# Tile results of a mixture-of-experts layer: added to the stored output rows by the indirect transfers

## The chip, the core and the metric

The kernel runs on one core of a Trainium2 chip. The metric is the device time of one execution in microseconds (us). TensorE (PE) multiplies matrices, VectorE (DVE) and ScalarE (ACT) work on rows of 128 partitions, GpSimd (POOL) issues the indirect transfers here, and SyncE (SP) issues all the plain ones. Every engine works through its own list in order and waits on semaphores.

## The reference, cut to what matters

The input is 128 sequences of 64 tokens with 128 features, 8192 tokens in all. Two layers run: cross attention and a mixture of chosen tokens, then a decoder block and a mixture of experts. The change lies in the last of these, in which `x` (behind the decoder block) gets two addends, one of a shared expert pair and one of the routed experts. Routing picks 2 of 4 groups per token and then 4 of the 8 experts in them:

```python
x = hidden_states.reshape(-1, D)                       # normalised x, D = 128
topk_idx, tw = _route(x, router_w, bias)               # 2 of 4 groups, 4 experts, weights
combine = (one_hot(topk_idx, 16) * tw[..., None]).sum(1)
h = einsum('td,edf->etf', x, gate_w)
u = einsum('td,edf->etf', x, up_w)
y = einsum('etf,efd->etd', silu(h) * u, down_w)
routed = einsum('etd,te->td', y, combine)
sh = silu(x @ sh_gate_w) * (x @ sh_up_w) @ sh_down_w
return x_before + routed + sh
```

## The kernel before, in words

All phases keep the tokens' rows in `x_res`, in SBUF, as 16 groups of 512 tokens (4 blocks of 128). The change lies in `late_phase`, which has three stages one behind the other.

- **Feed-forward stage**, 16 groups (`relu_step`). Beside it SP loads the experts' weights, POOL and ACT split them and SP stores the split halves in DRAM (`parts`). The routing of the first half of the tokens is computed here as well, and `find_slots` writes, beside each token's features, its weights and for each expert group the number of its result row.
- **Shared stage**, 16 groups (`products`, `shared_rows`, and `add_shared` on DVE, which adds the shared experts' result to `x_res`). The rest of the routing is computed beside it. From here on POOL sends the tokens' rows to DRAM (`send`, tensors `sent0` and `sent1`), sorted by expert group: 128 indirect transfers of 128 rows, two for each block of tokens, as each token has two groups.
- **Tiles**, 38 of 512 rows (`NTT`), 19 for each half of the tokens (`FROM[1]` is 19). A tile holds rows of one expert group and runs its four experts. For each, SP loads the sorted rows, the group's split weights and the down weights two or three tiles ahead (`load_rows`, `load_weights`, `load_down`), PE does the products, ACT and DVE weigh the results into `acc`, one of three buffers. Then POOL's `give_back` stores the tile's 512 result rows in the DRAM tensor `done` by four indirect transfers of 128 rows. `done` has two places for each token, and rows of no token go behind them. SP's `load_rows(19)` waits until every row of the second half has been sent.

On POOL the two kinds of transfer take turns: in each of tiles 1 to 16 there are four of `give_back` (tile before) and then three of `send`, and behind those of tile 17 the last two sends. No tile behind that sends.

The results come back by groups of 512 tokens. `load_back` (SP) loads both result rows of each token, 512 KB, `add_back` (DVE) adds the two to `x_res` by two additions, and `store_rows` (SP) stores the group in `out`. The eight groups of the first half go between tiles 21 and 31 (`BACK_AT` is 21). The eight of the second half come behind the last tile, with three buffers for the loaded rows; two of them lie where the weights were loaded (`late_raw`), the third is `late_back`.

The names in the profile: `done`, `sent`, `parts` and `out` are DRAM tensors, L1350 is `give_back`, L1342 `send`, L1243 `load_back`, L1248 `store_rows`, L1232 `load_rows`, L1212 `load_weights`, L2042 `add_shared`, L2053 and L2055 the two additions of `add_back`, L1596 the turning of a tile's rows on PE (`turn_rows`), L1630 and L1644 PE's last step of a tile and of the shared experts.

Of the kernel before, what the change touches and what calls it, by code (L numbers as in the profile page):

```python
# [7 lines left out]
F32 = mybir.dt.float32  # L8
# [3 lines left out]
ALU = mybir.AluOpType  # L12
# [3 lines left out]
P = 128  # L16
# [19 lines left out]
for _n, _w in [("a0", ATTN_W), ("ident", P), ("headmask", 4), ("a1", ATTN_W), ("a2", ATTN_W),  # L36
# [4 lines left out]
               ("tileno", 32), ("four_ones", 4), ("treset4", 64), ("greset", 64),  # L41
# [910 lines left out]
RESULTS = 2 * NG * TOK  # L952


# [23 lines left out]
BACK_AT = FROM[1] + 2  # L978


def late_phase(nc, ps, C, x_res, xw, y_res, gate_in, up_in, down_in, sent, done, parts, out):
# [6 lines left out]
    with ExitStack() as ctx:  # L988
        def sb(name, shape, dt=F32):
# [66 lines left out]
        order = sb("order", [P, EG * CT])  # L1056
# [27 lines left out]
        WB, DB, XR, AB, BB = 3, 3, 2, 3, 3  # L1084
# [7 lines left out]
        behind = sb("behind", [P, NTT, TILES])  # L1092
        to_i = sb("to_i", [P, NTT, TILES], I32)
        acc = sb("acc", [P, AB, TILES, D])

        back = [t.rearrange("p (t j d) -> p t j d", t=TILES, j=2) for t in (
            raw[:, 0].rearrange("p a e n -> p (a e n)"), raw[:, 1].rearrange("p a e n -> p (a e n)"),
            sb("back2", [P, TILES * 2 * D])[:, :])]
# [37 lines left out]
        NS = 14  # L1136
# [14 lines left out]
        to_partly = sem("to_partly")  # L1151
# [10 lines left out]
        back_here = [sem(f"back_here{i}_") for i in range(BB)]  # L1162
        first_added = sem("first_added")
        both_added = sem("both_added")
# [24 lines left out]
        def _(sp):  # L1189
# [45 lines left out]
            def load_back(g):  # L1235
                if g in (CHUNKS[0][0], CHUNKS[1][0]):

                    last = FROM[1] - 1 if g == 0 else NTT - 1
                    for i in range(AB):
                        sp.wait_ge(returned[i], uses(last, i, AB, 16 * TILES))  # L1240
                if g >= BB:
                    sp.wait_ge(both_added, g - BB + 1)
                sp.dma_start(back[g % BB], done[2 * TOK * g:2 * TOK * (g + 1), :].rearrange("(t p j) d -> p t j d", p=P, j=2)  # L1243
                             ).then_inc(back_here[g % BB], 16)
# [35 lines left out]
            assert BACK_AT + 2 + CHUNKS[0][1] <= NTT  # L1280
            lo, hi = CHUNKS[1]
            for g in range(lo, lo + BB):
                load_back(g)
            for g in range(lo, hi):
                if g + BB < hi:
                    load_back(g + BB)
                store_rows(g)
            sp.wait_ge(out_stored, 16 * NG)

        @block.gpsimd  # L1290
        def _(pool):
# [609 lines left out]

# [917 lines left out]
```

## Time and profile before

| what | us |
|---|---|
| median of 3 runs | 1954.93 (1947.66 to 1955.56) |
| the profiled execution | 1951.97 |
| its span in the profile | 1950.2 |
| PE busy | 1775.5 (91%) |
| DVE busy | 1482.5 (76%) |
| ACT busy | 978.8 (50%) |
| POOL busy | 615.0 (32%) |

Of the span, the late phase takes about the last third: the shared stage ends at 1549, the tiles at 1916, and the rest is the return of the results. Busy shares are averages over stages with different limits, so the rows that count are those of a stage or of the chain of waits at its end. The profiled execution is 2.96 us under the median.

### The profile page before, as it was taken

The page shows a single profiled execution, that of the slowest core. Times are in us where ns is not written, and L with a number is a line of the kernel's source. Part 1 is how long each engine was busy: PE and PEld are TensorE (multiplying, and loading weights), DVE is VectorE, ACT ScalarE, POOL GpSimd, SP SyncE. Part 2 cuts the span into 40 slices and gives each one's busy share as a digit, 9 for nine tenths or more (in the row PEclk, how much of TensorE's full clock was granted, in tenths as well). Part 3 has the DMA queues.
Part 4 walks back from the last instruction along what each step waited for, and adds up shares of the span by engine and source line. Part 5 has one row for each costly group of instructions (what it writes and reads, how often), then busy time and mean ns, then how long its engine had stood idle before and what let it go on. Part 6 is the DMA issues. An engine that isn't in the chain of part 4 may idle for free. (4 is left out here: it accounts for less than half of the span.)

```text
span 1950.2 us, 48736 instructions
## 1 busy us (share of the span) xinstructions
PE 1775.5 (91%) x18012; PEld 1356.2 (70%) x18012; DVE 1482.5 (76%) x4059; ACT 978.8 (50%) x2040; POOL 615.0 (32%) x754
## 2 busy tenths in 40 slices
PE   7999998688887999999999999989979999999993
PEld 4666666577774666666667666657667788888883
DVE  5777777677744888888888888867968877768875
ACT  4666664466663555555555545445545344434441
POOL 1111111111101223322322222245674467644432
PEclk8999999899997999999999999989989999999997
DMA  3000000000001121112001001003012366657854
GB/s 146 23 32 22 32 22 1 1 1 1 1 1 47 63 76 50 62 64 73 23 23 32 22 22 32 1 30 109 13 37 72 117 223 223 218 179 262 262 184 146
DMA packets 71778, 143.52 MB, mean 74 GB/s; under 512 B 8944, under 2 KB 35952, under 8 KB 66032
## 3 DMA queue, kind: packets, MB, share of 16 engines
q1 hardware_dynamic: 60656, 122.37, 19.1%
q0 software_dynamic: 11008, 19.68, 2.9%
q8 instruction: 65, 1.06, 0.2%
q14 instruction: 49, 0.40, 0.1%
HBM read 93.96 MB, written 48.05 MB: 73 GB/s over the span
## 5 line engine op out<-in xcount | busy, mean ns | idle before, releaser
L555 DVE TENSOR_REDUCE mx<-ps 128x8 f32<-128x512 f32 x384 | 261.9, 682 | 160.7 <-PE ps L775 160.6
L446 ACT ACTIVATE ex<-ps 128x512 f32<-128x512 f32 x384 | 230.2, 599 | 261.7 <-PE ps L796 259.8
L796 PE MATMUL ps<-pack,sh 128*128 128x128 f32 x1536 | 251.0, 286 | 31.7 <-DVE sh L557 30.9
L557 DVE TENSOR_TENSOR sh<-ps,mx 128x512 f32<-128x512 f32 x384 | 265.4, 691 | 13.2
L812 PEld LDWEIGHTS ps<-vblk,ex 128*64 128x64 f32 x6144 | 212.6, 139 | 65.6 <-issue 65.6
L812 PE MATMUL ps<-vblk,ex 128*64 128x32 f32 x6144 | 255.5, 226 | 0.0
L796 PEld LDWEIGHTS ps<-pack,sh 128*128 128x128 f32 x1536 | 169.1, 142 | 123.6 <-issue 65.2
L1464 ACT ACTIVATE late_hT<-ps 128x512 f32<-128x512 f32 x184 | 110.2, 599 | 273.2 <-PE ps L1583 273.2
L775 PE MATMUL ps<-kblk,qd 32*64 32x256 f32 x3072 | 205.7, 383 | 1.4 <-issue 1.4
L1350 POOL DMA_INDIRECT done<-late_acc,late_to_i x152 | 147.1, 968 | 158.1 <-DVE late_acc L2035 120.9
L413 ACT ACTIVATE kblk<-ps,bkm,pack 128x512 f32<-128x512 f32 x192 | 139.0, 782 | 20.6 <-PE ps L740 20.6
L1342 POOL DMA_INDIRECT sent<-rows_in,late_slot_i x128 | 124.9, 976 | 75.1 <-DVE late_x_lo L1995 41.5
L775 PEld LDWEIGHTS ps<-kblk,qd 32*64 32x64 f32 x3072 | 108.1, 133 | 52.7 <-issue 7.0
L2035 DVE SCALAR_TENSOR_TENSOR late_acc<-ps,late_w,late_acc 128x128 f32<-128x128 f32 x456 | 128.2, 343 | 11.6 <-ACT late_acc L1475 10.7
L1581 PE MATMUL ps<-late_x_lo,late_wbuf 128*128 128x512 f32 x304 | 133.0, 437 | 1.4 <-DVE late_x_lo L1995 1.4
L2025 DVE TENSOR_TENSOR late_hT<-ps,late_hT 128x512 f32<-128x512 f32 x123 | 84.5, 687 | 50.7 <-PE ps L1583 46.9
L1583 PE MATMUL ps<-late_x_hi,late_wbuf 128*128 128x512 f32 x304 | 119.9, 394 | 0.0
L1582 PE MATMUL ps<-late_x_hi,late_wbuf 128*128 128x512 f32 x304 | 119.3, 393 | 0.0
L1630 PEld LDWEIGHTS ps<-late_down,late_hT 128*128 128x128 f32 x808 | 105.6, 191 | 8.3 <-issue 0.3
L348 POOL TENSOR_TENSOR zg<-z,pack 128x256 f32<-128x256 f32 x64 | 40.9, 640 | 216.6 <-DVE z L600 216.6
L1630 PE MATMUL ps<-late_down,late_hT 128*128 128x128 f32 x808 | 106.4, 275 | 0.1
L452 ACT ACTIVATE onT<-ps,pack 128x256 f32<-128x256 f32 x96 | 45.5, 474 | 105.9 <-PE ps L821 105.9
(317 smaller groups left out, 3437.1 us busy)
## 6 DMA issues: line engine op xcount, KB each, us to landing
late_wbuf<-parts SPq DMA_DIRECT2D x38, 1024.0 KB, 5.8
sent<-rows_in SPq DMA_DIRECT2D x24, 592.0 KB, 3.7
late_rows<-sent SPq DMA_DIRECT2D x38, 296.0 KB, 3.4
late_down<-in_down SPq DMA_DIRECT2D x38, 256.0 KB, 2.8
ctxT<-in_ctx SPq DMA_DIRECT2D x32, 256.0 KB, 2.8
late_raw<-done SPq DMA_DIRECT2D x11, 512.0 KB
sent<-rows_in SPq DMA_DIRECT2D x6, 888.0 KB, 5.1
x_res<-in_x SPq DMA_DIRECT2D x16, 256.0 KB, 2.9
```

The costliest lines, as they stand in the source:

```text
L413: last = nc.scalar.activation(kblk[:, s, :, j, :], by_batch(bank), ACT.Identity, bias=L.bkm[:, j:j + 1], scale=headmask[:, j:j + 1])
L446: nc.scalar.activation(ex[:, u % 2], UB[u % 4].rearrange("p (c n) -> p c n", n=P), ACT.Exp).then_inc(e_ready, 1)
L555: nc.vector.tensor_reduce(mx[:, u % 2], sc, AX.X, ALU.max).then_inc(max_done, 1)
L557: nc.vector.tensor_tensor(sh[:, u % 4].rearrange("p (h k) -> p h k", k=S), sc, mx[:, u % 2].unsqueeze(2).broadcast_to((P, HH, S)), ALU.sub ...
L775: last = nc.tensor.matmul(outs[w][64 * b:64 * b + 64, t * HQ * S:(t + 1) * HQ * S], qd[rows, s, n * S:(n + 1) * S], kblk[rows, s, n].rearr ...
L796: last = nc.tensor.transpose(UB[u % 4][:, c * P:(c + 1) * P], sh[:, u % 4, c * P:(c + 1) * P], ident)
L812: last = nc.tensor.matmul(OB[m][64 * b:64 * b + 64, col:col + 32], ex[:, u % 2, c, b * S:(b + 1) * S], vblk[:, s, 2 * (2 * m + t) + b, pai ...
L1342: nc.gpsimd.indirect_dma_start(sent[c], bass.IndirectOffsetOnAxis(slot_i[:, j, t:t + 1], 0), xw[:, t, :], None).then_inc(sent_off[c], 16)
L1350: nc.gpsimd.indirect_dma_start(done, bass.IndirectOffsetOnAxis(to_i[:, tile, t:t + 1], 0), acc[:, tile % AB, t, :], None).then_inc(returne ...
L1581: nc.tensor.matmul(out, hi, x_lo[:, n % 2], start=True, stop=False)
L1630: last = nc.tensor.matmul(YB[k % 2][:, t * D:(t + 1) * D], act_[job % 3][:, t * P:(t + 1) * P], down[:, tile % DB, e], start=True, stop=True)
L2035: last = V.scalar_tensor_tensor(acc[:, tile % AB, t], y[:, t], w5[:, tile % 3, t, e:e + 1], acc[:, tile % AB, t], ALU.mult, ALU.add)
```

## The change

The tensor `done` goes, and with it `load_back`, `add_back`, their buffer, the semaphores and the tokens' double result places. In their place:

- SP stores `x_res` with the shared result in `out` already in the shared stage. `store_rows(g)` now waits for `shared_added`, and the 16 stores stand ahead of and between the first loads of the tiles: ten ahead of the first weights (`STORED_W`), four ahead of the first rows (`STORED_R`), two behind them.
- `give_back` writes to `out` with `compute_op=ALU.add`: the transfer adds the 128 rows to those that lie there. Rows of no token get a number behind the output, and the transfer leaves them out by its bound (`bounds_check`, `oob_is_err=False`).
- Ahead of its four transfers `give_back` waits for those of the tile before to have landed (`returned`), as the same token can stand in both; the first waits for the 16 stores.
- A token's result number needs no count of its groups any more: `find_slots` loses the scan `order` (L1904), and `own_weights` one of two small operations.
- SP ends with a wait for the last three tiles' transfers.

```diff
             def store_rows(g):
-                sp.wait_ge(both_added, g + 1)
+                sp.wait_ge(shared_added, g + 1)
...
             for i in (0, 1):
                 sp.wait_ge(parts_stored[i], 32)
+            for g in range(STORED_W):
+                store_rows(g)
             for tile in range(WB):
                 load_weights(tile)
             for tile in range(DB):
                 load_down(tile)
+            for g in range(STORED_W, STORED_R):
+                store_rows(g)
             for tile in range(XR):
                 load_rows(tile)
+            for g in range(STORED_R, NG):
+                store_rows(g)
...
-                if 0 <= tile - BACK_AT < CHUNKS[0][1]:
-                    load_back(tile - BACK_AT)
-                if 0 <= tile - BACK_AT - 2 < CHUNKS[0][1]:
-                    store_rows(tile - BACK_AT - 2)
...
-            sp.wait_ge(out_stored, 16 * NG)
+            for i in range(AB):
+                sp.wait_ge(returned[i], uses(NTT - 1, i, AB, 16 * TILES))
...
                 pool.wait_ge(weighed, GE * (tile + 1))
                 pool.wait_ge(to_ready, tile + 1)
+                if tile == 0:
+                    pool.wait_ge(out_stored, 16 * NG)
+                else:
+                    pool.wait_ge(returned[(tile - 1) % AB], uses(tile - 1, (tile - 1) % AB, AB, 16 * TILES))
                 for t in range(TILES):
-                    nc.gpsimd.indirect_dma_start(done, bass.IndirectOffsetOnAxis(to_i[:, tile, t:t + 1], 0),
-                                                 acc[:, tile % AB, t, :], None).then_inc(returned[tile % AB], 16)
+                    nc.gpsimd.indirect_dma_start(out, bass.IndirectOffsetOnAxis(to_i[:, tile, t:t + 1], 0),
+                                                 acc[:, tile % AB, t, :], None, bounds_check=NG * TOK - 1, oob_is_err=False,
+                                                 compute_op=ALU.add).then_inc(returned[tile % AB], 16)
...
-                V.tensor_tensor_scan(order[:, 0:ng], C["greset"][:, 0:ng], chosen, 0.0, ALU.mult, ALU.add
-                                     ).then_inc(placing, 1)
...
-                if 0 <= tile - BACK_AT - 1 < CHUNKS[0][1]:
-                    add_back(tile - BACK_AT - 1)
...
-            for g in range(*CHUNKS[1]):
-                add_back(g)
```

At the end of SP's list stood, behind the last load of the tiles (a wait can carry the name of an earlier phase's semaphore that had the same number):

```order
L1219 DMA late_down<-in_down 128x512
L1243 DMA late_back2<-done 128x4x256 [waits late_returned2_,late_both_added,late_returned1_,late_returned0_]
L1243 DMA late_raw<-done 128x4x256 [waits late_both_added] x2
L1243 DMA late_back2<-done 128x4x256 [waits late_both_added]
L1248 DMA out<-x_res 128x4x128 [waits late_both_added]
L1243 DMA late_raw<-done 128x4x256 [waits late_both_added]
L1248 DMA out<-x_res 128x4x128 [waits late_both_added]
```

and now stands, with nothing behind it:

```order
L1205 TENSOR_LOAD late_tid_i [waits late_y_ready]
L1205 ISA x2
L1206 ISA
L1206 DMA late_down<-in_down 128x512
L985 UNCONDITIONAL_BRANCH [waits late_returned2_,late_returned1_,late_returned0_]
```

The whole return of the second half is gone from the list. On POOL, around the last sends (`sent1`), the order before was, four transfers of a tile's results and then the sends:

```order
L1350 DMA done<-late_acc,late_to_i 35840x128 [waits a0_later_set,late_weighed]
L1350 DMA done<-late_acc,late_to_i 35840x128 x3
L1342 DMA sent1<-rows_in,late_slot_i 16896x148 x3
L1350 DMA done<-late_acc,late_to_i 35840x128 [waits a0_later_set,late_weighed]
L1350 DMA done<-late_acc,late_to_i 35840x128 x3
L1342 DMA sent1<-rows_in,late_slot_i 16896x148 x2
```

and now is:

```order
L1328 DMA out<-late_acc,late_to_i 8192x128 [waits late_returned2_,a0_consts_set,late_weighed]
L1328 DMA out<-late_acc,late_to_i 8192x128 x3
L1314 DMA sent1<-rows_in,late_slot_i 16896x148 x3
L1328 DMA out<-late_acc,late_to_i 8192x128 [waits late_returned0_,a0_consts_set,late_weighed]
L1328 DMA out<-late_acc,late_to_i 8192x128 x3
L1314 DMA sent1<-rows_in,late_slot_i 16896x148 x2
```

Nothing moved there, but each group of four has the wait for the landing of the group before, and the sends stand behind that wait. The built program also has one register move ahead of each of these transfers, for the bound, which the lists leave out. At the start of the tiles' loads on SP stands now, where the weights' load (L1198) stood first before:

```order
L1225 DMA out<-x_res 128x4x128 [waits late_shared_added,a0_stats_done,a0_vblk_set]
L1225 DMA out<-x_res 128x4x128 [waits late_shared_added] x9
L1198 TENSOR_LOAD late_tid_i [waits a0_rstd2]
L1198 ISA x2
L1199 ISA
L1199 DMA late_wbuf<-parts 128x2048
```

The tiles' first weights stand behind ten stores, each with its own wait.

## Rows read from the trace of the kernel before

**Rows 1.** Chain that ended last, its end; columns: start us, us, what.
```profile
1920.81 0.95 POOL done L1350
...
1924.60 2.23 DMA done<-late_acc,late_to_i
1926.89 0.38 SPq L1243
...
1945.85 0.69 DVE x_res L2055
```

**Rows 2.** Stretches at the end; engines' busy us (x instructions), PEclk, DMA share, GB/s.
```profile
1948.00:1948.50 0.50, 0.00 (x0) 0.00 (x0) 0.00 (x0) 0.00 (x0) 0.00 (x0) 0.50 0.82 239
1948.50:1949.00 0.50, 0.00 (x0) 0.00 (x0) 0.00 (x0) 0.00 (x0) 0.00 (x0) 0.50 0.00 0
```

**Rows 3.** Stretches of the tiles: PE, PEld, DVE, ACT, POOL, then as above.
```profile
1565.00:1715.00 150.00, 150.00 (x947) 133.93 (x945) 114.47 (x331) 61.41 (x142) 106.20 (x111) 1.00 0.68 215
1732.00:1916.00 184.00, 184.00 (x1155) 164.26 (x1154) 147.90 (x416) 74.73 (x174) 76.07 (x78) 1.00 0.68 222
```

**Rows 4.** POOL in order of time; start us, us, instruction [idle before <-releaser].
```profile
1658.97 0.96 POOL L1350 DMA_INDIRECT done<-late_acc,late_to_i  x1 [1.00 <-DVE late_acc L2035]
...
1662.77 0.95 POOL L1350 DMA_INDIRECT done<-late_acc,late_to_i  x1 [0.30 <-issue]
...
1666.56 0.96 POOL L1342 DMA_INDIRECT sent<-rows_in,late_slot_i  x1 [0.30 <-issue]
1668.51 0.96 POOL L1350 DMA_INDIRECT done<-late_acc,late_to_i  x1 [0.99 <-DVE late_acc L2035]
...
1716.53 0.96 POOL L1350 DMA_INDIRECT done<-late_acc,late_to_i  x1 [1.29 <-DVE late_acc L2035]
...
1722.86 0.96 POOL L1342 DMA_INDIRECT sent<-rows_in,late_slot_i  x1 [0.30 <-issue]
```

**Rows 5.** The chain in order of time where tile 19 starts.
```profile
1722.86 2.38 DMA sent<-rows_in,late_slot_i
...
1726.02 2.81 DMA late_rows<-sent
```

**Rows 6.** PE in order of time, the turning of tile 19's rows.
```profile
1728.96 0.30 PE L1596 MATMUL ps<-pack,late_rows 128*128 128x128 f32 x1 [4.62 <-DMA late_rows<-sent]
```

**Rows 7.** POOL's two kinds of transfer by line: ns min/median/max; landing of L1342.
```profile
L1350 POOL DMA_INDIRECT done<-late_acc,late_to_i x152: 953/960/1137, 1563.5 to 1924.6; - x152
...
L1342 POOL DMA_INDIRECT sent<-rows_in,late_slot_i x128: 957/963/1235, 1394.5 to 1722.9; - x128
...
DMA to landing us min/median/max: 2.3/2.4/6.5
```

**Rows 8.** POOL in order of time, the last tile but one's last transfer.
```profile
1917.29 0.96 POOL L1350 DMA_INDIRECT done<-late_acc,late_to_i  x1 [0.30 <-issue]
```

**Rows 9.** DVE in order of time: `add_shared` of groups 9 and 13.
```profile
1518.12 0.68 DVE L2042 TENSOR_TENSOR x_res<-ps,x_res 128x512 f32<-128x512 f32 x1
...
1540.47 0.68 DVE L2042 TENSOR_TENSOR x_res<-ps,x_res 128x512 f32<-128x512 f32 x1
```

**Rows 10.** SP in order of time: the loads of the first two tiles' rows.
```profile
1530.84 1.43 SPq L1232 DMA_DIRECT2D late_rows<-sent  x2
```

**Rows 11.** The chain where the first tile starts: tile 0's rows turned.
```profile
1547.68 0.45 PE ps L1596 x4
```

**Rows 12.** DMA issues by line: KB each, median us from issue to landing.
```profile
late_wbuf<-parts SPq DMA_DIRECT2D x38, 1024.0 KB, 5.8
...
late_rows<-sent SPq DMA_DIRECT2D x38, 296.0 KB, 3.4
...
out<-x_res SPq DMA_DIRECT2D x16, 256.0 KB, 4.5
```

**Rows 13.** Two lines: the removed scan on DVE; a register move, here on SP.
```profile
L1904 DVE TENSOR_TENSOR_SCAN late_order<-pack,late_gin x4: 256/268/278, 1387.0 to 1535.1; 128x64 f32<-128x64 f32 x4
...
L1232 SPq MOVE late_rows<-sent x38: 29/29/37, 1530.8 to 1885.6; - x38
```

More of the change, by code:

```diff
@@ L976, with late_phase @@
 SEND_AT, SENDS_R, SENDS_S, SENDS_0, SENDS_1 = 10, 4, 3, 6, 3
-BACK_AT = FROM[1] + 2
-def late_phase(nc, ps, C, x_res, xw, y_res, gate_in, up_in, down_in, sent, done, parts, out):
+STORED_W, STORED_R = 10, NG - 2
+def late_phase(nc, ps, C, x_res, xw, y_res, gate_in, up_in, down_in, sent, parts, out):
     F = 4
@@ L1135, in late_phase @@
         counts_read = sem("counts_read")
-        NS = 14
+        NS = 13
         placing = sem("placing")
@@ L1233, in load_rows @@
                              ).then_inc(rows_loaded[tile % XR], 16)
[L1235 to L1244, printed above, removed]
             def store_rows(g):
-                sp.wait_ge(both_added, g + 1)
+                sp.wait_ge(shared_added, g + 1)
                 sp.dma_start(out[g * TOK:(g + 1) * TOK, :].rearrange("(t p) d -> p t d", p=P), rows_of(x_res, g)
@@ L1903, in find_slots @@
                     dve.wait_ge(placing, before(0))
-                V.tensor_tensor_scan(order[:, 0:ng], C["greset"][:, 0:ng], chosen, 0.0, ALU.mult, ALU.add
-                                     ).then_inc(placing, 1)
-                dve.wait_ge(placing, before(1))
                 dve.wait_ge(yT_ready, hi)
                 dve.wait_ge(summed, hi)
-                V.tensor_tensor(to, by_tile(order), C["result"][:, tiles].unsqueeze(2).broadcast_to((P, n, EG)), ALU.add
-                                ).then_inc(placing, 1)
+                V.tensor_copy(to, C["result"][:, tiles].unsqueeze(2).broadcast_to((P, n, EG))).then_inc(placing, 1)
                 dve.wait_ge(counts_read, b + 1)
                 V.tensor_copy(by_group(total_s), by_tile(total_t).rearrange("p t g -> p g t")).then_inc(placing, 1)
-                dve.wait_ge(placing, before(3))
+                dve.wait_ge(placing, before(2))
                 V.tensor_tensor_scan(upto[:, 0:ng], C[f"treset{hi - lo}"], total_s[:, 0:ng], 0.0, ALU.mult, ALU.add
                                      ).then_inc(placing, 1)
+                dve.wait_ge(placing, before(3))
+                V.tensor_tensor(by_group(pos), by_group(upto), by_group(total_s), ALU.subtract).then_inc(placing, 1)
                 dve.wait_ge(placing, before(4))
-                V.tensor_tensor(by_group(pos), by_group(upto), by_group(total_s), ALU.subtract).then_inc(placing, 1)
-                dve.wait_ge(placing, before(5))
                 if lo == CHUNKS[c][0]:
@@ L2012, in own_weights @@
                 dve.wait_ge(w5_ready, tile + 1)
-                result = w5[:, tile % 3, :, GE]
-                V.tensor_scalar(behind[:, tile, :], result, float(RESULTS), float(TOK * tile), ALU.is_ge, ALU.mult
-                                ).then_inc(to_partly, 1)
-                dve.wait_ge(to_partly, tile + 1)
-                V.tensor_tensor(to_i[:, tile, :], behind[:, tile, :], result, ALU.add).then_inc(to_ready, 1)
+                V.tensor_copy(to_i[:, tile, :], w5[:, tile % 3, :, GE]).then_inc(to_ready, 1)
             def product(k):
@@ L2047, in need @@
                 return old // SH + 1 if old < SH * NG else NG + old - SH * NG + 1
-            def add_back(g):
-                xs = rows_of(x_res, g)
-                dve.wait_ge(back_here[g % BB], uses(g, g % BB, BB))
-                dve.wait_ge(shared_added, NG)
-                V.tensor_tensor(xs, xs, back[g % BB][:, :, 0], ALU.add).then_inc(first_added, 1)
-                dve.wait_ge(first_added, g + 1)
-                V.tensor_tensor(xs, xs, back[g % BB][:, :, 1], ALU.add).then_inc(both_added, 1)
             bias_parts()
@@ L2736, in build @@
         attention_phase(nc, ps, C, x_res, y_res, x_in, ctx_in, key_mask, (1, 2), sent=sent, empty=xw[:, 0:TILES])
-        done = nc.dram_tensor("done", (RESULTS + NTT * TOK, D), F32, kind="Internal").ap()
         parts = nc.dram_tensor("parts", (EG, P, 4 * GE * D), F32, kind="Internal").ap()
-        late_phase(nc, ps, C, x_res, xw, y_res, gate_in, up_in, down_in, sent, done, parts, out)
+        late_phase(nc, ps, C, x_res, xw, y_res, gate_in, up_in, down_in, sent, parts, out)
 def kernel(**inputs):
@@ L2795 @@
         put(f"treset{hi - lo}", np.broadcast_to(np.arange(EG * n) % n > 0, (P, EG * n)))
-    put("greset", np.broadcast_to(np.arange(64) % EG > 0, (P, 64)))
-    put("result", 2 * (P * np.arange(NG * TILES)[None] + row[:, None]) - 1)
-    put("spare", RESULTS + TILES * row[:, None] + np.arange(TILES)[None])
+    put("result", P * np.arange(NG * TILES)[None] + row[:, None])
+    put("spare", NG * TOK + TILES * row[:, None] + np.arange(TILES)[None])
     put("glowmask", np.broadcast_to(np.tril(np.ones((4, 4)), -1).reshape(1, -1), (P, 16)))
```

38 lines of the change are left out of this document (10 added, 28 removed).

## The prediction, as put on record before the run

> **What bounds the kernel now.** I read the chain of waits from its end first. The last tile's four result transfers end it: the last one starts at 1924.60 and lands 2.23 us later, at 1926.83. Behind that PE has nothing left; SP loads result rows, DVE adds them, SP stores, and DVE's last addition ends at 1946.54 [rows 1]. The DMA engines still move data until 1948.5 and then nothing, so 1.7 us of the 1950.2 are closing work [rows 2]. From 1926.83 to 1948.5, 21.7 us are nothing but the return of the second half.
>
> Second, the stretches of the tiles: in both, PE is busy for all of the stretch (150.00 of 150.00, 184.00 of 184.00 us) at full clock [rows 3]. PE sets the pace of a tile there, and DVE, ACT and the return of the first half lie beside it.
>
> Third, POOL in order of time, as all that is new happens there. A tile's period is 9.54 us (1658.97 to 1668.51). In it POOL issues four result transfers and three sends, each 0.96 us with 0.30 between. The last send ends at 1667.52, and the next tile's transfer starts 0.99 later, 0.30 of which is the usual distance: POOL has 0.69 us to spare in a tile [rows 4]. It matters because of one place: the rows of tile 19 can be loaded only when the last send has landed. That send stands behind tile 16's four result transfers (1716.53 to 1721.28) [rows 4], lands 2.38 us after its start, then comes the load of 2.81 [rows 5], and PE has waited 4.62 us when the rows are there [rows 6]. So POOL is not the bound of the tiles, but it is 0.69 us a tile away from it, and every us by which it is late with the last send is a us of PE.
>
> **The change part by part.**
>
> *The return of the second half goes:* 21.7 us, all on the path, as nothing else runs. What stays behind the last landing is SP's wait and the closing 1.7 us. This is the one large term.
>
> *The return of the first half goes from the tiles' stretch:* eight groups of two additions, 0.69 us each [rows 1], 11 us of DVE, and their loads and stores. PE is busy throughout [rows 3], so I count nothing.
>
> *A transfer that adds has to read its destination too.* No row shows one. Its landing is at least as long as the plain one (2.23 us) [rows 1], and I bound it above by a second pass of the longest plain one of the chain, another 2.38 [rows 5]. I take 1.0 more, under the middle, as the same 64 KB pass and only the reading in DRAM is added. It is on the path once, behind the last tile: +1.0.
>
> *Its issue on POOL.* Each has one register move more; a move on SP's list takes 0.03 us [rows 13]. Beyond that, the rows shown are plain: 0.96 us both for rows of 512 bytes and for rows of 592 [rows 7], so bytes cost nothing there, and the rows that are now left out should gain nothing. What could cost is the listing of the destination a second time, as a source. Bounds: 0.03 if it costs nothing, 0.99 (0.96 again) if the listing doubles. I take 0.13, near the lower bound, because the only rows that differ in what is listed do not differ in time. Four are 0.52 a tile, inside the 0.69 to spare. On the path they stand twice: behind tile 16's results ahead of the last sends, and at the end, 0.5 each: +1.0.
>
> *The wait for the tile before* (`returned`). Queued behind it on POOL are four transfers and three sends, and behind the last sends SP's load and PE. From the start of a tile's last result transfer (1662.77) to the first of the next tile (1668.51) are 5.74 us [rows 4]; with 2.23 + 1.0 it is over 2.5 us early. At the end the distance is shorter, as no sends lie between: tile 36's last transfer starts at 1917.29 [rows 8], would land at 1920.5, and tile 37's first starts at 1920.81 [rows 1]. Hidden by 0.3; at the upper bound of the landing (4.61) it costs 1.1.
>
> *The stores move ahead.* On SP the first weights now wait for group 9's `add_shared`, which ends at 1518.80 [rows 9]; three loads of 5.8 us to landing [rows 12] are there long before tile 0 needs them near 1549. The first rows wait for group 13's, which ends at 1541.15 [rows 9], instead of starting at 1530.84 [rows 10]. With a store and the reading of a register ahead (two such loads span 1.43 us, 1.1 apart [rows 10]) I put that load at 1542.5 and its landing, 3.4 later [rows 12], at 1545.9; PE turns those rows at 1547.68 [rows 11]. Hidden by 1.8 us; if the store ahead slows the load by more, up to 1 us is lost. The last stores, 4.5 us to landing [rows 12], are there around 1554, and the first result transfer starts at 1563.5 [rows 7].
>
> *The scan in `find_slots`:* four of 0.27 us [rows 13]; 1.1 us of gain at most, nothing taken.
>
> The sum: -21.7 + 1.0 + 1.0 = -19.7. The profiled execution took 1951.97, so 1932.3. It is 2.96 under the median of the runs, so against the median: 1954.93 - 19.7 = 1935.2, and I say 1935. The case's own range: with nothing for the landing, 0.03 an issue (0.2 in all) and the scan's gain -22.6, which is 1929.4 on the profiled execution; with the landing at its upper bound (2.4 and the wait's 1.1), 0.17 an issue (1.4 in all, all that the spare time holds) and 1 us for the first rows, -15.8, or 1939.1 on the median. 1929 to 1940.
>
> **The rivals.** Let d be the time by which each result transfer's issue grows. Up to 0.17 the spare time takes it. Beyond, POOL falls behind by 4d - 0.69 in each of the 16 periods between tile 0's transfers and tile 16's, the last sends are late by that sum, and PE waits for tile 19's rows. With 4d ahead of the last sends and 4d at the end, the change is 16 x (4d - 0.69) + 8d - 20.7.
>
> *Part of the gain is lost on POOL* (d from 0.17 to 0.44): at 0.30 it is 8.2 + 2.4 - 20.7 = -10.1, 1944.8. For it: 0.69 a tile is little. Against it: the equal issue times of both kinds [rows 7].
>
> *Slower: POOL becomes the bound of the first 19 tiles.* It decides from d = 0.44, an issue of 1.40 instead of 0.96. The mechanism is the second listing: if what POOL does for each row is done twice for the half that reads, then d is up to 0.99, and 16 x 3.27 + 7.9 - 20.7 = +39.5, 1994; halfway, at 0.65, +15.1, 1970. For it: 152 such transfers, at 1.26 us apart, are a cost in the number of rows and not in the bytes [rows 7]. Against it: no row shows that the read half is the one that takes the 0.96.
> The Trainium skill speaks for this rival: "Collectives: The Full Stack", section "The bandwidth ceiling: the fold count and why AG ≠ RS ≠ AR", says that an add inside the DMA needs two source reads and so two read descriptors for each piece where a copy needs one. No run here shows it yet; by that rule with POOL writing the lists one after the other the time would be the 1994 above, and with both halves written side by side somewhere under it.
>
> *The wait for the tile before becomes the pace.* If a landing takes X us from the start of the transfer, POOL is late by X - 5.74 a tile; it pays back the whole gain at X = 6.6 (16 x 0.86 + 4.4 + 3.1 = 21.3), and at 8 it is 36 + 5.8 + 4.5 - 21.7 = +24.6, 1980. For it: one landing of 6.5 among the sends [rows 7]. Against it: their median is 2.4, beside the same loads.
>
> **How the numbers follow.** Chances: the forecast 0.57; part of the gain lost 0.16; POOL the bound 0.19; the wait the pace 0.08. A measurement here can tell about 0.5% (9.8 us) from no change: faster is under 1945.2, slower is over 1964.7. Faster: 0.57 and 0.07 of the second case (d under 0.30), 0.64. Within: the other 0.09 of it and 0.06 of the third (d under 0.57), 0.15. Slower: 0.13 and 0.08, 0.21. The range goes down to 1928, a little under the case's own end, and up to 1970, d = 0.65; above that lie 0.08 of the third case and the 0.08 of the fourth, and 0.02 lie below.
>
> **What would show it.** In the profile of the changed kernel: nothing of DVE or SP between the last tile's transfers and the end, and under 5 us from the start of the last transfer to the span's end, else the first term is wrong. Result transfers on POOL of 1.0 to 1.1 us, and idle time ahead of each tile's first that DVE still ends; if POOL shows no idle time in tiles 1 to 16, it is the bound. PE's wait ahead of tile 19 between 4.6 and 6 us; each us above is POOL's lag. A wait of POOL that a DMA ends in the tiles means the fourth case. PE's wait ahead of tile 0's rows must not grow by more than 1 us. I am wrong above all if the issue of an adding transfer is longer than 1.13 us.

## The result, and the profile after

The changed kernel is slower. Its median is 1988.98 us (nine runs, 1981.62 to 1996.55) beside 1949.83 us for the kernel before (ten runs, 1943.61 to 1955.56): a ratio of 1.0203, 95% interval 1.0182 to 1.0224. The forecast was 1935 with a range up to 1970. The profiled execution took 1986.29 us, its span is 1984.5, so 34.3 more than the span of before.

First the page of the changed kernel: busy time, the software queue (packets, MB, share), and POOL's two kinds of transfer (L1328 is now `give_back`, L1314 `send`; behind the count busy us and mean ns).

```profile
span 1984.5 us, 48780 instructions
...
q0 software_dynamic: 28032, 18.13, 5.9%
...
L1328 POOL DMA_INDIRECT out<-late_acc,late_to_i x152 | 237.8, 1564 | 124.0 <-issue 43.9
...
L1314 POOL DMA_INDIRECT sent<-rows_in,late_slot_i x128 | 125.7, 982 | 74.3 <-DVE late_x_lo L1969 40.7
```

An issue of `give_back` takes 1.56 us where it took 0.96 [rows 7]; a plain `send` takes what it took. The same line by itself adds who waited for these transfers and how long they took to land.

```profile
L1328 POOL DMA_INDIRECT out<-late_acc,late_to_i x152: 1552/1555/1626, 1559.4 to 1976.8; - x152
...
  POOL out L1328: 43.2, 16
  ACT late_acc L1454: 27.0, 12
...
DMA to landing us min/median/max: 2.7/4.0/6.5
```

The next tile's transfers on POOL waited 43.2 us for a landing, and ACT another 27.0 for a free `acc`. In order of time (columns as in [rows 4]), POOL in the first 19 tiles:

```profile
1722.95 1.62 POOL L1328 DMA_INDIRECT out<-late_acc,late_to_i  x1 [0.30 <-issue]
...
1728.62 1.55 POOL L1328 DMA_INDIRECT out<-late_acc,late_to_i  x1 [0.30 <-issue]
1730.47 0.99 POOL L1314 DMA_INDIRECT sent<-rows_in,late_slot_i  x1 [0.30 <-issue]
...
1734.32 1.61 POOL L1328 DMA_INDIRECT out<-late_acc,late_to_i  x1 [0.30 <-issue]
...
1754.48 0.98 POOL L1314 DMA_INDIRECT sent<-rows_in,late_slot_i  x1 [0.31 <-issue]
```

A tile's period is 11.37 us (1722.95 to 1734.32) instead of 9.54 [rows 4], and POOL has nothing but the usual 0.30 between its instructions, here and in most of the first 16 periods: it is the bound. The first transfer of tile 0 starts at 1559.4 (before: 1563.5), the last send at 1754.5 (before: 1722.9) [rows 4, 7], which is 35.7 us more between the two. PE pays for it where tile 19's rows are turned:

```profile
1760.43 1.08 PE L1575 MATMUL ps<-pack,late_rows 128*128 128x128 f32 x4 [23.73 <-DMA late_rows<-sent]
```

It waited 23.73 us there (before 4.62 [rows 6]), 19.1 more. Inside the first 19 tiles it also waits 13.0 us for ACT, before the change not at all (columns: us in total, times, longest):

```profile
PE ps L1609 <- ACT late_acc L1454: 13.0, 9, 2.6
```

ACT weighs the results into `acc` and has no free one of its three buffers while POOL is late. With some 4 us that no row names, the first 19 tiles take 36 us more on PE; tile 0 began 4.6 us earlier than in the trace of before, so tile 19 starts 31.5 later. The stretches show the loss; columns as in [rows 3].

```profile
1549.00:1715.00 166.00, 154.54 (x951) 135.42 (x950) 111.13 (x314) 62.35 (x144) 125.91 (x96) 0.99 0.77 192
...
1765.00:1950.00 185.00, 183.56 (x1145) 162.88 (x1145) 134.84 (x377) 73.75 (x171) 111.61 (x72) 1.00 0.71 178
1979.50:1984.00 4.50, 0.00 (x0) 0.00 (x0) 0.00 (x0) 0.00 (x0) 0.00 (x0) 0.50 0.00 0
```

PE misses 11.5 us of 166 in the first stretch. In the second it is nearly all busy, and yet from the turning of tile 19's rows to tile 37's first transfer are 210.8 us (1760.43 to 1971.18) instead of 191.9 (1728.96 to 1920.81) [rows 1, 6], 18.9 more. PE's own part of that is small: its last product ends 195.0 us behind that turning instead of 190.3, 4.7 more, 3.0 of it waiting for ACT again. The other 14.2 are POOL's, which falls behind PE tile by tile, as far as the three buffers let it. PE is done 15.8 us ahead of tile 37's first transfer; before the change it was 1.6 (PE's last products and that transfer, after; then PE's before, the transfer is in [rows 1]):

```profile
1954.26 1.13 PE L1609 MATMUL ps<-late_down,late_hT 128*128 128x128 f32 x8
```

```profile
1971.18 1.55 POOL L1328 DMA_INDIRECT out<-late_acc,late_to_i  x1 [2.00 <-DMA out<-late_acc,late_to_i]
```

```profile
1918.08 1.13 PE L1630 MATMUL ps<-late_down,late_hT 128*128 128x128 f32 x8
```

So the busy share of PE does not show this loss; POOL's list does. No sends stand in it any more, and it waits (first the timeline, then the chain of waits at the same place: start us, us, what):

```profile
1938.54 1.55 POOL L1328 DMA_INDIRECT out<-late_acc,late_to_i  x1 [0.30 <-issue]
1942.67 1.55 POOL L1328 DMA_INDIRECT out<-late_acc,late_to_i  x1 [2.58 <-DMA out<-late_acc,late_to_i]
...
1948.25 1.55 POOL L1328 DMA_INDIRECT out<-late_acc,late_to_i  x1 [0.30 <-issue]
1952.43 1.55 POOL L1328 DMA_INDIRECT out<-late_acc,late_to_i  x1 [2.63 <-DMA out<-late_acc,late_to_i]
```

```profile
1938.54 3.28 DMA out<-late_acc,late_to_i
1941.82 0.02 issue
1941.84 0.04 POOLq L1326
...
1942.67 0.33 POOL out L1328
```

From the start of a tile's last transfer to the first of the next are 4.13 us: 3.28 until it has landed and 0.85 until POOL has issued again. With three more issues of 1.86 us that is a period of at least 9.71, over PE's 9.54, and in the mean 10.33 (206.6 us for the 20 from tile 17's first transfer to tile 37's; before 188.0), as many landings are longer.

At the end the return is gone as announced. The last transfer starts at 1976.76, lands 2.70 later, and then nothing moves for the 5.0 us to the span's end (before: 23.4 behind the last landing). Of these 5.0, SP waits 3.9 at the barrier that ends the stage (first SP's waits after the change, then before):

```profile
SPq L1260 <- DMA out<-late_acc,late_to_i: 51.8, 1, 51.8
SPq L985 <- PEq L985: 3.9, 1, 3.9
```

```profile
SPq L988 <- PEq L988: 0.2, 1, 0.2
```

The balance against before: +31.5 until tile 19 starts, +18.9 in tiles 19 to 37, +1.8 for the last tile's four issues, +0.5 for the last landing, -18.3 behind it: +34.4, the 34.3 of the two spans but for rounding.

### The profile page after: what moved, and what is told of

It reads as the page before. It is cut to its first block and busy times, and to the rows that moved or that the text cites. A ratio compares the mean times of both kernels' runs of the same rounds, so it can differ in the third digit from the quotient of the medians.

```text
span 1984.5 us, 48780 instructions
## 1 busy us (share of the span) xinstructions
PE 1778.5 (90%) x18012; PEld 1355.7 (68%) x18012; DVE 1454.3 (73%) x3985; ACT 977.5 (49%) x2040; POOL 705.5 (36%) x754
## 3 DMA queue, kind: packets, MB, share of 16 engines
q0 software_dynamic: 28032, 18.13, 5.9%
## 5 line engine op out<-in xcount | busy, mean ns | idle before, releaser
L1328 POOL DMA_INDIRECT out<-late_acc,late_to_i x152 | 237.8, 1564 | 124.0 <-issue 43.9
L1314 POOL DMA_INDIRECT sent<-rows_in,late_slot_i x128 | 125.7, 982 | 74.3 <-DVE late_x_lo L1969 40.7
```

What stands on the lines that cost most here:

```text
L1314: nc.gpsimd.indirect_dma_start(sent[c], bass.IndirectOffsetOnAxis(slot_i[:, j, t:t + 1], 0), xw[:, t, :], None).then_inc(sent_off[c], 16)
L1328: nc.gpsimd.indirect_dma_start(out, bass.IndirectOffsetOnAxis(to_i[:, tile, t:t + 1], 0), acc[:, tile % AB, t, :], None, bounds_check=NG * ...
```

## The experiments

The theory (A): the adding makes the issue long; in the first 19 tiles POOL's list is the pace and its lag ends at tile 19; in the second 19 the wait for the landing is the pace (A2). The rivals: the bound on the row number makes the issue long (B), the wait costs nothing of its own (C), the wait costs everything (D).

**The adding taken out.**

```diff
-                                                 acc[:, tile % AB, t, :], None, bounds_check=NG * TOK - 1, oob_is_err=False,
-                                                 compute_op=ALU.add).then_inc(returned[tile % AB], 16)
+                                                 acc[:, tile % AB, t, :], None, bounds_check=NG * TOK - 1, oob_is_err=False).then_inc(returned[tile % AB], 16)
```

> The changed kernel with the adding taken out of the result transfers: they write their rows over the output's rows, so the sums are not formed (each stored row is overwritten by a result row). The early stores, the bound on the row number and the wait for the tile before stay. Theory A (the adding makes the issue on POOL long, 1.56 instead of 0.96 us): issues of 0.96 to 0.99, landing near 2.3, no lag on POOL in the first 19 tiles (PE waits under 6 us for tile 19's rows), no wait for a landing in the second 19; the time is that of before less the return at the end, 1949.8 - 21.7, plus some 3 us for the longer closing: 1930 to 1934. Rival B (the bound on the row number makes the issue long): issues of 1.56 stay, PE waits some 24 us for tile 19's rows, but landings of 2.3 no longer pace the second half: about 1965.

1934.66 us, ratio 0.9917 (0.9887 to 0.9946), 0.7 above the range. The page:

```profile
q0 software_dynamic: 11008, 18.12, 2.7%
...
L1328 POOL DMA_INDIRECT out<-late_acc,late_to_i x152 | 149.8, 986 | 159.2 <-DVE late_acc L2003 60.0
```

The issue is back at 0.98 us, so the bound and its register move cost about 0.02 and the adding 0.57. Theory B is out. PE waits 6.6 us at tile 19, a little over the 6 expected. One miss: POOL still waited 59.3 us for landings, which I had expected gone; the longest of these waits is 5.97 us, so by this profile plain landings too can be far over 2.3. They cost nothing there, as PE is busy for 170.00 of the 170 us from 1730 to 1900. The packets fit as well: (28032 - 11008) / 152 is 112 more for each adding transfer.

**The bound taken out, the adding kept.**

```diff
+            for g in range(NG + 1):
+                sp.dma_start(sums[g * TOK:(g + 1) * TOK, :], x_in[g % NG * TOK:(g % NG + 1) * TOK, :]).then_inc(out_stored, 16)
             for i, array in enumerate((gate_in, up_in, down_in)):
...
-                    nc.gpsimd.indirect_dma_start(out, bass.IndirectOffsetOnAxis(to_i[:, tile, t:t + 1], 0),
-                                                 acc[:, tile % AB, t, :], None, bounds_check=NG * TOK - 1, oob_is_err=False,
-                                                 compute_op=ALU.add).then_inc(returned[tile % AB], 16)
+                    nc.gpsimd.indirect_dma_start(sums, bass.IndirectOffsetOnAxis(to_i[:, tile, t:t + 1], 0),
+                                                 acc[:, tile % AB, t, :], None, compute_op=ALU.add).then_inc(returned[tile % AB], 16)
```

> The changed kernel with the adding but without the bound on the row number: the transfers add into a tensor of their own, 512 rows longer than the output, which is filled early by a copy from DRAM to DRAM; the output gets the early stores alone (the routed experts' part is missing from it). Theory A: issues stay at 1.56 us, landing at 2.7 or more, and the time stays within 0.5% of the changed kernel, 1979 to 1999. Rival B: issues fall to 0.96 to 1.0 and the time falls to about 1935.

2000.21 us (four runs), ratio 1.0262 (1.0201 to 1.0323), 1.2 above the range, and issues of 1.555 us, as with the bound. From the first transfer to the last send are 195.1 us, as in the changed kernel. It starts its first transfer 7.8 us later (1567.22), behind the copies that now stand ahead of SP's loads; that would account for most of the 11 us, though no run takes it apart.

**Plain transfers, POOL delayed.** Against e1_plain:

```diff
+                    if TILES * tile + t:
+                        pool.wait_ge(idled, TILES * tile + t)
+                    nc.gpsimd.tensor_tensor(idle[:, :], C["pack"][:, 0:256], C["pack"][:, 0:256], ALU.add).then_inc(idled, 1)
                     nc.gpsimd.indirect_dma_start(out, bass.IndirectOffsetOnAxis(to_i[:, tile, t:t + 1], 0),
```

> The kernel of e1_plain (no sums formed) with a POOL addition of 256 columns, some 0.64 us, ahead of each of the 152 plain result transfers: POOL loses time, while the transfers and their landing stay plain. Theory A1 (POOL's lost time in the first 19 tiles reaches PE at tile 19 one for one): each transfer comes 0.7 to 0.8 us later on POOL, 4 of them less 0.69 is 2.1 to 2.5 us a tile, over 16 tiles 34 to 40 us, all of it before tile 19's rows; in the second half landings of 2.3 us stay hidden, so it is e1_plain plus 36 to 44, about 1970 to 1976. Rival: if POOL's lost time is hidden (ACT's or DVE's work or SP's loads set the pace of the first half) the time stays within 10 us of e1_plain.

1962.56 us, 27.9 more than e1_plain and not the 36 to 44 expected. The addition took part of the usual pause's place, so the delay was smaller than I had put it:

```profile
1604.32 1.01 POOL L1333 DMA_INDIRECT out<-late_acc,late_to_i  x1 [0.17 <-issue]
1605.33 0.64 POOL L1332 TENSOR_TENSOR late_idle<-pack 128x256 f32<-128x256 f32 x1
1606.14 1.00 POOL L1333 DMA_INDIRECT out<-late_acc,late_to_i  x1 [0.17 <-issue]
```

The transfers come 1.81 us apart instead of 1.295, so the delay is 0.515 each. PE waits 23.6 us for tile 19's rows, as in the changed kernel, with no adding at all. The prediction's arithmetic with the spare time of e1_plain (0.69 less 4 x 0.03 for its own longer spacing) gives 16 x (4 x 0.515 - 0.57) + 8 x 0.515 = 28.0. The same with the adding's spacing (1.86, so 0.565) gives 1934.7 + 31.6 = 1966: POOL's lag alone explains that much, and 23 us of the changed kernel are not in it.

**Two tensors by turns, so that a tile waits for the tile two before.**

```diff
+            for g in range(NG):
+                sp.dma_start(sums[g * TOK:(g + 1) * TOK, :], x_in[g * TOK:(g + 1) * TOK, :]).then_inc(out_stored, 16)
...
-                    pool.wait_ge(out_stored, 16 * NG)
-                else:
-
-                    pool.wait_ge(returned[(tile - 1) % AB], uses(tile - 1, (tile - 1) % AB, AB, 16 * TILES))
+                    pool.wait_ge(out_stored, 16 * 2 * NG)
+                elif tile >= 2:
+
+                    pool.wait_ge(returned[(tile - 2) % AB], uses(tile - 2, (tile - 2) % AB, AB, 16 * TILES))
                 for t in range(TILES):
-                    nc.gpsimd.indirect_dma_start(out, bass.IndirectOffsetOnAxis(to_i[:, tile, t:t + 1], 0),
+                    nc.gpsimd.indirect_dma_start((out, sums)[tile % 2], bass.IndirectOffsetOnAxis(to_i[:, tile, t:t + 1], 0),
```

> The changed kernel with the tiles adding by turns into two tensors, even tiles into the output and odd tiles into a second one (filled early by a copy from DRAM to DRAM, and not added to the output, which lacks half of the routed experts' part): each tile waits for the tile two before instead of the one before. Issues, bound and adding stay. Theory A2 (in the first 19 tiles POOL's issues are the pace, in the second 19 the wait for the landing of the tile before): the first half stays as in the changed kernel (PE waits some 23 us at tile 19), the period in the second half goes from 10.33 back to 9.4 to 9.6 us, 15 to 19 us less: about 1970 to 1974. Rival C (POOL's longer issues are the pace of both halves, the wait only fills what is left): the time stays within 5 us of the changed kernel. Rival D (the wait is what costs in both halves): 40 us or more less, under 1950.

1968.99 us, ratio 1.0091 (1.0054 to 1.0127), beside 1.0203: 20 us less than the changed kernel and 1.0 under the range, with issues and packets as there. POOL in the second half now waits for DVE's results and for no landing:

```profile
1870.82 1.56 POOL L1330 DMA_INDIRECT out<-late_acc,late_to_i  x1 [2.43 <-DVE late_acc L2006]
...
1880.34 1.55 POOL L1330 DMA_INDIRECT sums<-late_acc,late_to_i  x1 [2.38 <-DVE late_acc L2006]
```

The period is 9.52. From tile 17's first transfer to tile 37's are 188.1 us instead of 206.6, as many as before the change (188.0). Tile 37's first transfer comes 2.2 us behind PE's last product instead of 15.8. The first half gives 4.4 more (190.6 instead of 195.1 from the first transfer to the last send); PE still waits 23.7 us at tile 19. The copies, which stand ahead of SP's loads, are a likely reason that tile 0 starts 6.3 us later here (1549.15 instead of 1542.89); from there to the last transfer are 22.8 us less than in the changed kernel. That is A2, and the 1969 is near the 1966 of POOL's lag alone. C and D are both out.

**One send less beside each of the first tiles.**

```diff
-SEND_AT, SENDS_R, SENDS_S, SENDS_0, SENDS_1 = 10, 4, 3, 6, 3
+SEND_AT, SENDS_R, SENDS_S, SENDS_0, SENDS_1 = 10, 4, 4, 6, 2
```

> The changed kernel with one send more ahead of each group in the shared experts' stage (4 instead of 3) and so two instead of three sends beside each of the first 19 tiles; the computation is whole. Theory A1 (POOL's list is the pace of the first 19 tiles): a tile takes POOL 4 x 1.86 + 2 x 1.27 = 10.0 instead of 11.3 us, 0.5 over PE's 9.54, so PE waits some 5 to 12 us instead of 24 for tile 19's rows and the time falls by 14 to 22 us, to 1967 to 1975. Rival: were the landings or the loads the pace there, the time would stay within 5 us of the changed kernel.

1985.51 us, ratio 1.0168 (1.0146 to 1.0190): 3.5 us under the changed kernel's median, and the rival's row. The list did get shorter, in six of the first 16 tiles to a period of 10.1 us. But the others took 10.5 to 11.7 and one 13.7, and in six of these ten POOL now waits for a landing that had stood hidden behind the third send. The page, for the whole run:

```profile
L1328 POOL DMA_INDIRECT out<-late_acc,late_to_i x152 | 237.7, 1564 | 140.0 <-DMA out<-late_acc,late_to_i 63.2
```

Of these 63.2 us (changed kernel 43.2), 8.2 lie in the first 18 tiles, where the changed kernel has 1.0; the rest is the second half. From the first transfer to the last send are 183.9 us instead of 195.1, so 11 of the 14 to 22 came. PE still waited 21.4 us for tile 19's rows; most of the 11 came off its waits for a free `acc` inside the tiles, 6.7 instead of 13.0 us. In the first half too the list and the landing lie close behind each other, and shortening one alone uncovers the other. The 11 did not reach the end: the second half took 213.1 us from tile 17's first transfer to tile 37's instead of 206.6. As e10_last_store below, whose tiles are those of the changed kernel, took 213.8 there, the waits of this half differ by 7 us between runs, and which part of that is the edit's stays open.

**What an issue is made of.** The changed kernel and e1_plain with half the rows in each transfer (the half-row edit is the same in both):

```diff
-                    nc.gpsimd.indirect_dma_start(out, bass.IndirectOffsetOnAxis(to_i[:, tile, t:t + 1], 0),
-                                                 acc[:, tile % AB, t, :], None, bounds_check=NG * TOK - 1, oob_is_err=False,
+                    nc.gpsimd.indirect_dma_start(out, bass.IndirectOffsetOnAxis(to_i[0:64, tile, t:t + 1], 0),
+                                                 acc[0:64, tile % AB, t, :], None, bounds_check=NG * TOK - 1, oob_is_err=False,
```

> The changed kernel with 64 instead of 128 rows in each result transfer (the other half of the results is left out). Theory A (the issue is paid row by row): 0.8 to 0.95 us an issue instead of 1.56, no lag on POOL in the first half, landings shorter by up to 1 us, about 1932 to 1940. Rival E (a fixed second step for each adding instruction): 1.3 to 1.56 an issue, 1955 to 1985.

> The kernel of e1_plain (no sums formed) with 64 instead of 128 rows in each result transfer, half of the results left out. It says what part of the 0.6 us that adding costs is paid by the row: with adding, 64 rows took 1.40 and 128 rows 1.56 us, so 0.16 for 64 rows. Theory H (adding costs a fixed step): 0.78 to 0.86 an issue here, some 0.6 under the adding one of 64 rows. Rival I (plain issues have no part by the row, and the part by the row is what adding brings): 0.95 to 0.98, so 0.43 for the fixed step and the rest by the row. Time within 10 us of e1_plain.

The lines of `give_back`, adding first, then plain:

```profile
L1328 POOL DMA_INDIRECT out<-late_acc,late_to_i x152: 1394/1402/1491, 1557.2 to 1946.2; - x152
```

```profile
L1328 POOL DMA_INDIRECT out<-late_acc,late_to_i x152: 903/907/931, 1555.1 to 1917.1; - x152
```

With adding, "paid row by row" (A) missed and the fixed step (E) hit. Without, the 0.907 lies between the two ranges, 0.78 to 0.86 (H) and 0.95 to 0.98 (I), so neither hit: both parts grow. 64 rows less save 0.15 us with adding (1.555 to 1.402) and 0.08 without (0.983 to 0.907). By the line through these two points an adding issue is 1.25 us and 2.4 ns a row, a plain one 0.83 us and 1.2 ns a row; of the 0.57 that adding costs, 0.42 are a fixed step. The single times were 1958.39 and 1929.41 us.

**When SP sees the last landing.**

```diff
                 sp.wait_ge(returned[i], uses(NTT - 1, i, AB, 16 * TILES))
+            sp.dma_start(parts[0, :, 0:D], x_res[:, 0, :]).then_inc(out_stored, 16)
+            sp.wait_ge(out_stored, 16 * (NG + 1))
```

> The changed kernel with one more store of 64 KB by SP behind its last wait for the result transfers, and a wait for it. It shows when SP sees the last landing. Theory F (SP sees it within 1 us, and the rest of the 5.0 us without any transfer is the program's own end): the store starts within 1.5 us of the last result transfer's landing, and the span grows by 1 to 4 us. Rival G (the semaphore of the last software transfer comes some 3 us late): the store starts over 3 us behind the last packet of the result transfers.

```profile
1986.32 1.55 POOL L1330 DMA_INDIRECT out<-late_acc,late_to_i  x1 [0.30 <-issue]
1989.06 0.36 SPq L1261 DMA_DIRECT2D parts<-x_res  x1
```

The store starts 2.74 us behind the start of the last transfer, whose landing takes 2.7: SP sees it at once (F). The single time was 1995.93, within the changed kernel's own runs, so it can't tell whether the span grew by the 1 to 4 us expected. From the landing to the span's end are 5.1 us with the store and its wait, and 5.0 without them: the store fits into a time in which SP waits anyway. The rest of the 5.0 us lies in the barrier behind it. That POOL, the only engine that has just worked, comes to it late is what I take from the 0.2 us of before, where POOL had been done for over 20 us; no run shows it directly.

**The change in the second half alone.**

```diff
+                if 0 <= tile - 1 < NG - CHUNKS[1][0]:
+                    store_early(CHUNKS[1][0] + tile - 1)
...
+                if tile == FROM[1]:
+                    pool.wait_ge(early_stored, 16 * (NG - CHUNKS[1][0]))
+                elif tile > FROM[1]:
+                    pool.wait_ge(returned[(tile - 1) % AB], uses(tile - 1, (tile - 1) % AB, AB, 16 * TILES))
...
+                    if tile < FROM[1]:
+                        nc.gpsimd.indirect_dma_start(done, bass.IndirectOffsetOnAxis(to_i[:, tile, t:t + 1], 0),
+                                                     acc[:, tile % AB, t, :], None).then_inc(returned[tile % AB], 16)
+                    else:
+                        nc.gpsimd.indirect_dma_start(out, bass.IndirectOffsetOnAxis(to_i[:, tile, t:t + 1], 0),
+                                                     acc[:, tile % AB, t, :], None, bounds_check=NG * TOK - 1, oob_is_err=False,
+                                                     compute_op=ALU.add).then_inc(returned[tile % AB], 16)
```

> The kernel before with the change made in the second half alone: the first 19 tiles write their rows plainly and are returned by loads and additions as before; groups 8 to 15 are stored early, and tiles 19 to 37 add onto the output's rows, each behind the landing of the tile before. Theory A2 (in the second 19 tiles the wait for the landing is the pace): PE waits 4 to 6 us for tile 19's rows as before, the period of the second half is 10.1 to 10.4 instead of 9.4 to 9.55 us, 17 to 19 us in all, and the end gives back 16 (18.4 less 2.3 of landing): 1947 to 1954, within 0.5% of the kernel before. Rival C (POOL's longer issues alone cost, and they fit into the second half, where no sends are): 1931 to 1936.

1964.12 us, ratio 1.0069 (1.0045 to 1.0093). PE's wait at tile 19 is 4.6 us as before, so the first half is as it was. The second half is worse than expected: 220.4 us from tile 17's first transfer to tile 37's, beside 188.0 before, 32 more where I expected 17 to 19. As POOL falls further behind, PE loses time too, 11.6 of the 170 us from 1730 to 1900. The waits are longest, up to 7.01 us, where the return of the first half runs beside them (its last store starts at 1848.95):

```profile
1796.56 1.55 POOL L1361 DMA_INDIRECT out<-late_acc,late_to_i  x1 [7.01 <-DMA out<-late_acc,late_to_i]
...
1832.68 1.55 POOL L1361 DMA_INDIRECT out<-late_acc,late_to_i  x1 [5.19 <-DMA out<-late_acc,late_to_i]
...
1899.44 1.55 POOL L1361 DMA_INDIRECT out<-late_acc,late_to_i  x1 [4.22 <-DMA out<-late_acc,late_to_i]
```

Behind the return they are 3.3 to 4.6 us beside the tiles' own loads, and behind 1920, when these are over as well, 2.6 (DMA share 0.88 from 1790 to 1853, 0.67 from 1853 to 1915, 0.20 behind). So a landing that something waits for seems also to cost what the loads beside it add to it; no run changes those loads alone.

**The same, and a wait only where the expert group changes.**

```diff
+            def grant(tile):
+                if tile > FROM[1] + 1:
+                    sp.wait_ge(returned[(tile - 2) % AB], uses(tile - 2, (tile - 2) % AB, AB, 16 * TILES))
...
+                least = uses(tile - 1, (tile - 1) % AB, AB, 16 * TILES)
+                sp.wait_ge(returned[(tile - 1) % AB], sp.value_load(
+                    wait_i[0:1, tile:tile + 1], min_val=least - 16 * TILES, max_val=least))
+                sp.sem_inc(granted, 1)
...
-                    pool.wait_ge(returned[(tile - 1) % AB], uses(tile - 1, (tile - 1) % AB, AB, 16 * TILES))
+                    pool.wait_ge(granted, tile - FROM[1])
```

SP calls `grant` once for each tile from 20 on; `wait_i`, made by DVE behind the table of tiles, holds the count for all four transfers of the tile before where the group changes, and 64 less where it does not.

> The kernel of h1_second_half, but a tile waits for the landing of the tile before only where the expert group changes between them (tiles of one group hold each token once, so their rows differ); every tile waits for the tile two before. SP does these waits, by a number that DVE works out from the table of tiles, and lets POOL go on by a semaphore. Theory A2: all but four of the waits are gone, the second half runs at 9.4 to 9.6 us a tile, the gain at the end stays: 1932 to 1938, 0.6 to 0.9% faster than the kernel before. Rival C: the same time as h1_second_half, within 3 us. If SP lets POOL go on too late, it is slower than that.

1931.75 us, ratio 0.9908 (0.9886 to 0.9930), 0.3 under the range: faster than both kernels. The two kernels' stretch from 1730 to 1900, h1_second_half and then this one:

```profile
1730.00:1900.00 170.00, 158.38 (x976) 139.12 (x975) 125.75 (x354) 64.26 (x150) 88.16 (x60) 0.99 0.82 222
```

```profile
1730.00:1900.00 170.00, 170.00 (x1070) 151.76 (x1069) 138.23 (x389) 69.93 (x162) 107.83 (x71) 1.00 0.84 222
```

PE is busy throughout again, with the same long issues and the same loads beside them, so it was the wait and not the issue that made the second half slow. SP's permission still came late seven times (12.9 us of POOL's waiting), which leaves a little to be had.

## Why the prediction was wrong

- **The issue of an adding transfer** is the step that failed first. The prediction put 0.13 us on it, "near the lower bound, because the only rows that differ in what is listed do not differ in time". It is 0.60 longer (1.56 against 0.96), and of that the adding is 0.57 (e1_plain). That row only showed that 512 and 592 bytes cost the same; it said nothing on a transfer that reads its destination, and the right value lay inside the bounds that stood beside it (0.03 to 0.99). The sentence "I am wrong above all if the issue of an adding transfer is longer than 1.13 us" came true.
- **The rival "POOL becomes the bound of the first 19 tiles"** had the right mechanism, place and arithmetic. With d = 0.60 it gives 16 x (2.4 - 0.69) + 4.8 - 20.7 = +11.5, from POOL's lag alone, and e4_two_tensors, in which that lag is all that is left, stands at +19.2 (1968.99 against 1949.83). Of the gap of some 8 us, 3.3 are the closing (below); the copies that start its tiles late may be the rest, which no run takes apart. That the rival's upper end, 1994, stands near the measured 1989 is chance: its d of 0.99 did not come, and some 20 us of the 1989 are the wait's. Its reason, a cost in the number of rows, held in part: of a plain issue's 0.98 us, 0.15 are paid by the row (e11_plain_half).
- The Trainium skill, "Collectives: The Full Stack", section "The bandwidth ceiling: the fold count and why AG ≠ RS ≠ AR", speaks of two source reads and two read descriptors for an add inside the DMA. The runs agree with it in part. The part of the issue that grows with the rows did double here (1.2 to 2.4 ns a row); the fixed part grew by half (0.83 to 1.25 us), so the issue came to 1.56 and not to twice 0.96.
- **The wait for the tile before** was called hidden by over 2.5 us, and the rival in which it is the pace got a chance of 0.08. Both sides of that sum were off. The distance from a tile's last transfer to the next tile's first is 5.74 us only with plain issues; three issues that are 0.6 longer leave 3.9. The landing was put at 3.23; its median is 4.0, and 0.85 us pass before POOL has issued again. The two terms are not independent: the longer issue shrank the very time that was to hide the wait. The rival also counted it in the 16 periods with sends alone, while 42 of the 43 us that POOL waits lie behind them, where no sends stand. It costs 20 us in all (e4_two_tensors).
- **The return of the second half** was the large term, -21.7. It went, as announced: DVE and SP have nothing there. But the closing takes 5.0 us instead of 1.7, so -18.3.
- **The adding landing at the end** was mis-sized in the harmless direction: +0.5 instead of +1.0.
- **The early stores** are hidden as forecast: PE turns tile 0's rows at 1542.89, right behind the shared stage, with no wait. The scan's 1.1 us and the removed return of the first half show no gain that a row could tell.

## What to carry to other kernels

Before replacing a load and an addition by an adding transfer, look for how much room the issuing engine has per tile and what stands behind those transfers on it: here 0.6 us an issue took a list with 0.69 us to spare over its limit. Sums into the same rows also need order, and a wait for the last landing puts the whole latency into the loop; wait only between pieces that can share rows, and when one step gets longer, work out anew every distance that was to hide another. With buffers between two engines, the lag of the slower one need not show as idle time of the faster one: look at what is left to do when the faster one is done, here 15.8 us. Where the gain lies at the end only, change only the part that feeds the end.

## What the runs showed of the hardware that I had not expected

- An adding indirect transfer of 128 rows of 512 bytes takes POOL 1.56 us, a plain one 0.96 to 0.98; the bound on the row number costs about 0.02.
- It moves in 112 packets more than a plain one, 144 instead of 32 (from 1850 to 1900 us: 2880 packets for 20 transfers, and 672 for 21 in e1_plain), and with 64 rows in 64 fewer: (28032 - 18304) / 152. With plain transfers the count is 11008 for 64 rows as for 128. So adding takes a packet for each row and 16 more, and plain rows share packets.
- A stage whose last work is POOL's indirect transfers ends late at its barrier: SP waited 3.9 us there behind adding transfers and 6.0 behind plain ones (e1_plain), 0.2 where POOL had long been done.
